# Reordering ScalarE's copies around the start of a blocked triangular inversion, with the convolution steps that fill it

## The chip, the cores and the metric

One core of a Trainium2 chip runs the whole kernel. The metric is the device time of one execution in microseconds (us), lower is better. The execution that was profiled is one of the three that give the time before.

## The reference

A two-layer network over an input of 4 x 256 tokens with 256 features: layer 0 is an attention with 16 heads and a mixture of experts, layer 1 is a gated delta-rule attention followed by a second feed-forward part. The change lies in layer 1's attention. What it must compute:

```python
qkv = einsum('bth,ch->btc', x, W_qkv)          # q, k: 16 heads; v: 32 heads, all of width 128
conv = sum(w[None, :, j:j+1] * padded[:, :, j:j+T] for j in range(4))   # causal, 4 taps
qkvc = silu(conv)                              # split into q, k, v; q and k normalised
beta, decay = sigmoid(b_raw), exp(-exp(A_log) * softplus(a_raw + dt_bias))
def step(state, inp):                          # over the 256 tokens
    state = state * d_t
    delta = (v_t - k_t @ state) * b_t
    state = state + outer(k_t, delta)
    return state, q_t @ state
y = o * silu(z); y = y * rsqrt(mean(y * y) + 1e-6) * norm_w
out = einsum('btv,ov->bto', y, W_out)
```

## The kernel before

Layer 1 takes 16 rounds (`loop`), one for each key head `i`, each with two value heads, v = 0 and v = 1. The recurrence over tokens is done in chunks of 128 tokens: per round there are 8 triangular 128 x 128 systems for each value head (4 batches x 2 chunks), and each is inverted.

The inversion (`invert`) doubles the size of its inverted blocks six times, at the levels 2, 4, 8, 16, 32, 64 (level numbers li = 0 to 5). It begins with a preparation: VectorE (DVE) sets up the first blocks in `TT[v]`, TensorE (PE) transposes them (L828), ScalarE (ACT) rounds the system matrix to bf16 (`Nb[v]`, L1154) and copies the transpose into `Tm[v]` (L1156). Then each level goes, for v = 0 and v = 1, through four engine steps:

1. PE `corner(li, v)` (L803) multiplies `Tm` and `Nb`. It waits for ACT's copies of the level before.
2. DVE takes the part wanted out of the bank into `Xp` (L1394).
3. PE `grow(li, v)` multiplies it with `TT` and `TT` with it (L813 and L817).
4. ACT copies both results back, into `Tm` (L1164) and `TT` (L1168).

PE's order is `corner(li, 0)`, `grow(li-1, 1)`, a filler, `grow(li, 0)`, `corner(li, 1)`, a filler, and so on.

Work of the round after this one fills the gaps of these levels. For the next key head PE makes four projections (c = 0 to 3, two halves h each, L732). ACT's `conv_in(c, h)` reads each half out of its bank twice: into `sil[c]` scaled by the last tap (L1099) and into `pre[c % 2]` (L1100). DVE's `conv` then does the three other taps (`conv_step`, L1337, one instruction of 128 x 1024 for both halves each), of which the first needs both halves of `pre`. PE runs the two halves of c = 0 just ahead of the inversion.

Every engine's order is written out by hand. An engine takes its instructions strictly in that order. `fill[li][v]` is a list of fillers for level `li` and value head `v`. On ACT it runs ahead of the two copies of that level and head, on DVE behind the `Xp` of that level and head. `start` and `begin` hold work at the beginning of the inversion. In the meantime GpSimd (POOL) works through a list of its own: it scales the round before's `y` (L1650), then for v = 0 and v = 1 writes `Rb[v]` (L1671) and `V[v]` (L1673), and then touches up `N` (L1679).

The last round (i = 15) has no next one and so no fillers of this kind.

Of the kernel before, what the change touches and what calls it, by code (L numbers as in the profile page):

```python
# [559 lines left out]
def layer1_phase(nc, xnT, acc, y, ident, tabs, a, norm_w, g_dram, psum, cleared):  # L560
# [9 lines left out]
    with ExitStack() as ctx:  # L570
# [520 lines left out]
        def _(act):  # L1091
# [55 lines left out]
                               scale=krec[:, 2 * b + 1:2 * b + 2]).then_inc(s["qk_done"], 1)  # L1147

            def invert(i, fill, start=()):
                for f in start:  # L1150
                    f()
                for v in range(2):
                    act.wait_ge(s["n_done"], i * 8 + 7 + v)
                    act.activation(Nb[v][:, :, :, :], N[v][:, :, 0:3:2, :], ACT.Copy).then_inc(s["nb_done"], 1)  # L1154
                    act.wait_ge(s["t1_ready"], i * 2 + v + 1)
                    act.activation(Tm[v][:, :, :], psum[5 + 2 * v][:, :].bitcast(BF16).rearrange("p (n t) -> p n t", n=8),  # L1156
                                   ACT.Copy).then_inc(s["t_done"], 1)
                for li, lv in enumerate(LEVELS):
                    for v in range(2):
                        for f in fill[li][v]:  # L1160
                            f()
                        if lv != LEVELS[-1]:
                            act.wait_ge(s["tn_ready"], i * 10 + 2 * li + v + 1)
                            act.activation(left(Tm[v][:, :, :], lv).rearrange("p n g w -> p (n g) w"),  # L1164
                                           psum[5 + 2 * v][:, :].rearrange("p (a w) -> p a w", w=lv),
                                           ACT.Copy).then_inc(s["t_done"], 1)
                        act.wait_ge(s["ttn_ready"], i * 12 + 2 * li + v + 1)
                        act.activation(right(TT[v][:, :, :], lv).rearrange("p n g w -> p (n g) w"),  # L1168
                                       psum[4 + 2 * v][:, :].rearrange("p (a w) -> p a w", w=lv),
                                       ACT.Copy).then_inc(s["tt_done"], 1)  # L1170
# [35 lines left out]
            def body(j, slot, i):  # L1206
                nxt = after(j, slot, i)
                first = isinstance(i, int) and i == 0
                if not first:
                    square_y(i - 1, 0)  # L1210
                copy_v(i, 0)
                tanh_z(i, 0)
                copy_v(i, 1)
                tanh_z(i, 1)
                if not first:
                    square_y(i - 1, 1)
                tanh_z(i, 2)
                copy_qk(i, 0)
                copy_qk(i, 1)
                tanh_z(i, 3)  # L1220
                copy_qk(i, 2)
                key_norm(i)
                if not first:
                    root_y(i - 1)
                copy_qk(i, 3)
                fill = [([], []) for _ in LEVELS]
                if nxt:
                    _, ns, ni = nxt
                    for c, h, li, half in ((0, 1, 0, 1), (1, 0, 1, 0), (1, 1, 1, 1), (2, 0, 3, 0), (2, 1, 3, 1)):
                        fill[li][half].append(lambda c=c, h=h: conv_in(ns, ni, c, (h,)))  # L1230
                if not first:
                    for v, (li, h) in enumerate(((2, 0), (2, 1))):
                        fill[li][h].append(lambda v=v: copy_y(i - 1, v))
                if nxt:
                    fill[5][0].append(lambda: tanh_in(ni, 0))
                    fill[5][1].append(lambda: tanh_in(ni, 1))
                invert(i, fill, [lambda: conv_in(ns, ni, 0, (0,))] if nxt else ())
                if first:
                    act.wait_ge(ev["f_var"], 1)
                    act.activation(f_std[:, :], f_std[:, :], ACT.Sqrt).then_inc(ev["f_std"], 1)  # L1240
                for v in range(2):
                    first_w(i, v, 0)
                if nxt:
                    conv_in(ns, ni, 3)
                    square(ni, 0)
                next_w(i, 0, 1)
                if nxt:
                    square(ni, 1)
                    batch_decays(ni, ns, 0)
                next_w(i, 0, 2)  # L1250
                if nxt:
                    tanh_in(ni, 2)
                    batch_decays(ni, ns, 1)
                for v in range(2):
                    round_r2(i, v)
                for v in range(2):
                    first_w(i, v, 1)
                if nxt:
                    batch_decays(ni, ns, 2)
                next_w(i, 1, 1)  # L1260
                if nxt:
                    tanh_in(ni, 3)
                next_w(i, 1, 2)
                if nxt:
                    batch_decays(ni, ns, 3)
# [63 lines left out]
        def _(dve):  # L1329
# [147 lines left out]
            def body(j, slot, i):  # L1477
                nxt = after(j, slot, i)
                dve.wait_ge(s["col_done"], i + 1)
                first = isinstance(i, int) and i == 0  # L1480
                if not first:
                    sum_y(i - 1, 0)
                gate_z(i, 0)
                gate_z(i, 1)
                matrices(i, slot, 0)
                gate_z(i, 2)
                matrices(i, slot, 1)
                if not first:
                    sum_y(i - 1, 1)
                    mean_y(1 - slot, i - 1)  # L1490
                matrices(i, slot, 2)
                matrices(i, slot, 3)
                fill = [([], []) for _ in LEVELS]
                mid, end = [[] for _ in range(6)], [[] for _ in range(6)]
                begin = [lambda: gate_z(i, 3)]
                if not first:
                    begin.append(lambda: inverse_y(i - 1))
                if nxt:
                    nj, ns, ni = nxt
                    cv = lambda c, *steps: (lambda: conv(ns, ni, c, steps))  # L1500
                    si = lambda c: (lambda: silu(ni, c))
                    begin.append(lambda: columns(nj, ns, ni))
                    for n, (li, h) in enumerate(((1, 0), (1, 1), (2, 0), (2, 1), (3, 0), (3, 1))):
                        fill[li][h].append(cv(n // 3, n % 3))
                if not first:
                    for n, (li, h) in enumerate(((4, 0), (4, 1), (5, 0), (5, 1))):
                        fill[li][h].append(lambda n=n: add_out(i - 1, n))
                if nxt:
                    fill[5][0].append(cv(2, 0))
                    fill[5][1].append(si(0))  # L1510
                    mid[0], end[0] = [si(1)], [cv(2, 1)]
                    mid[1], end[1] = [cv(2, 2)], [cv(3, 0)]
                    mid[2], end[2] = [cv(3, 1)], [cv(3, 2)]
                    mid[3], end[3] = [si(2)], [lambda: guard(ns, ni)]
                    mid[4] = [si(3)]
                if first:
                    fill[4][0].append(f_moments)
                invert(i, fill, begin)
                if first:
                    dve.wait_ge(ev["f_std"], 1)  # L1520
                    dve.reciprocal(f_rstd[:, :], f_std[:, :]).then_inc(ev["f_rstd"], 1)
                for c in range(2):
                    for a in range(3):
                        k = 3 * c + a
                        if first and k == 1:
                            f_scale()
                        if a:
                            update(i, c, a)
                        for f in mid[k]:
                            f()  # L1530
                        if a < 2:
                            for v in range(2):
                                left_over(i, v, c, a)
                        elif c == 0:
                            for v in range(2):
                                link(i, v)
                        for f in end[k]:
                            f()
                for v in range(2):
                    for h in range(2):  # L1540
                        gate_o(i, v, h)
                if nxt:
                    for v in range(2):
                        plain(v)
# [44 lines left out]
            for b in range(B):  # L1589
                c = slice(b * S, (b + 1) * S)  # L1590
# [247 lines left out]
```

## Time and profile before

| | |
|---|---|
| time before, median of 3 executions | 1806.56 us (1803.33 to 1809.62) |
| the profiled execution's own time | 1809.62 us |
| its span, first to last instruction | 1807.7 us |
| mean granted TensorE clock | 0.981 |
| busy: PE, DVE, ACT, POOL | 95%, 78%, 62%, 36% of the span |
| layer 1's rounds | from about 560 us to the end |

In the rows "PE" are matmuls, "PEld" are weight loads, L1168 is line 1168 of the kernel. A row of the timeline has the start in us from the span's beginning, the duration in us, engine, line, operation, what is written and read with shapes, how many instructions are merged into the row, and in brackets how long the engine sat idle before it and what ended that. The matmuls' ends are modelled. Where a row stands for one round, it is the round i = 8, whose inversion begins near 1237 us.

### The profile page before, as it was taken

The numbers are of one execution on the slowest core, as the hardware profiler recorded it, in microseconds if no ns is written. First come the engines' busy times: TensorE is split into PE (matmuls) and PEld (weight loads), VectorE is DVE, ScalarE is ACT, GpSimd is POOL, SyncE is SP. The second block draws the span as 40 slices with busy tenths as digits, with TensorE's granted clock in tenths as the row PEclk, the third lists the DMA queues.
The fourth block names the chain that finished last, engine by engine and source line by source line (L and its number), as shares of the span: only waits on it lengthen the run. The fifth ranks groups of instructions, "written<-read, shape, count | busy, mean of one in ns | idle before, by whom it ended". The sixth has DMA issues, their size and how long they took to land.

```text
span 1807.7 us, 34414 instructions
## 1 busy us (share of the span) xinstructions
PE 1708.7 (95%) x13208; PEld 1321.9 (73%) x13208; DVE 1415.2 (78%) x2421; ACT 1125.8 (62%) x2154; POOL 654.4 (36%) x474
## 2 busy tenths in 40 slices
PE   7899999999989987999999999999999999999986
PEld 5676766767665666787787787877877877878875
DVE  7888888888867368788878878888888788788853
ACT  3335353443434465778768768777787687787762
POOL 2222213122214053615516426336156164163340
PEclk9999999999998997999999999999999999999998
DMA  3111010101003200110110101101101101111000
GB/s 137 35 59 43 33 67 33 67 33 67 34 3 102 76 19 1 36 59 25 37 55 29 36 25 60 36 25 36 59 25 36 59 25 36 36 49 36 7 2 24
DMA packets 51448, 75.17 MB, mean 42 GB/s; under 512 B 3392, under 2 KB 41792, under 8 KB 51312
## 3 DMA queue, kind: packets, MB, share of 16 engines
q1 hardware_dynamic: 51312, 73.28, 12.5%
q8 instruction: 94, 1.54, 0.3%
q14 instruction: 42, 0.34, 0.1%
HBM read 72.03 MB, written 1.25 MB: 41 GB/s over the span
## 4 chain that ended last, share of the span: by engine, by line
PE 57%; DVE 10%; issue 2%; ACT 1%; DVEq 0%; ACTq 0%
PE bank L732 12%; PE bank L912 6%; PE bank L752 5%; DVE d_sil L1337 4%; PE bank L867 3%; PE bank L790 3%; PE bank L803 2%; PE bank L762 2%; PE bank L817 2%; PE bank L813 2%; PE bank L855 2%; PE bank L888 2%; DVE d_Rb L1410 2%; PE bank L890 2%; PE bank L889 2%
## 5 line engine op out<-in xcount | busy, mean ns | idle before, releaser
L1658 POOL TENSOR_TENSOR d_dec<-d_dec,d_qk 128x384 f32<-128x384 f32 x128 | 139.0, 1116 | 641.3 <-DVE d_N L1373 602.7
L1337 DVE SCALAR_TENSOR_TENSOR d_sil<-d_pre,d_w,d_sil 128x1024 f32<-128x1024 f32 x192 | 297.5, 1550 | 4.5 <-ACT d_pre L1100 4.2
L732 PE MATMUL bank<-xnT,d_w 128*128 128x512 f32 x480 | 243.2, 619 | 0.0
L189 PE MATMUL bank<-xnT,a_w 128*128 128x512 f32 x512 | 236.4, 595 | 0.0
L1394 DVE CAST_PREDICATED d_X<-tables_sb,bank 128x512 bf16<-128x512 int32 x192 | 134.3, 700 | 89.5 <-PE bank L803 76.3
L489 POOL TENSOR_TENSOR a_hidc<-a_hid,a_comb 128x512 f32<-128x512 f32 x32 | 44.4, 1388 | 294.9 <-DVE a_hid L336 294.9
L189 PEld LDWEIGHTS bank<-xnT,a_w 128*128 128x128 f32 x512 | 90.7, 192 | 78.7 <-issue 78.7
L1164 ACT ACTIVATE d_T<-bank 128x512 bf16<-128x512 f32 x160 | 100.2, 626 | 67.2 <-PE bank L813 64.7
L867 PE MATMUL bank<-d_W,d_N 128*128 128x128 f32 x1024 | 130.6, 281 | 2.0 <-DVE d_W L1415 1.9
L752 PE MATMUL bank<-d_w,xnT 128*128 128x256 f32 x512 | 130.0, 388 | 0.0
L912 PE MATMUL bank<-d_wo,d_yT 128*128 128x256 f32 x512 | 127.1, 393 | 0.9 <-ACT d_yT L1197 0.9
L508 ACT ACTIVATE a_sg<-a_sm 128x384 f32<-128x384 f32 x64 | 33.0, 515 | 151.3 <-DVE a_sm L341 151.3
L867 PEld LDWEIGHTS bank<-d_W,d_N 128*128 128x128 f32 x1024 | 123.0, 193 | 3.8 <-DVE d_W L1415 2.0
L1168 ACT ACTIVATE d_TT<-bank 128x512 bf16<-128x512 f32 x192 | 118.9, 619 | 2.9 <-PE bank L817 2.9
L481 POOL TENSOR_TENSOR a_qT<-a_rot_a,a_rot_b 128x512 f32<-128x512 f32 x64 | 81.4, 1271 | 99.7 <-DVE a_rot_b L325 99.7
L1410 DVE TENSOR_TENSOR d_Rb<-d_V,bank 128x512 bf16<-128x512 f32 x128 | 85.0, 683 | 38.1 <-PE bank L867 36.2
L732 PEld LDWEIGHTS bank<-xnT,d_w 128*128 128x128 f32 x480 | 80.3, 192 | 44.0 <-issue 44.0
L1644 POOL TENSOR_TENSOR d_dec<-d_dec,tables_sb 128x512 f32<-128x512 f32 x64 | 99.2, 1579 | 15.5 <-DMA d_dec<-decay_scratch 15.5
L912 PEld LDWEIGHTS bank<-d_wo,d_yT 128*128 128x128 f32 x512 | 93.7, 193 | 11.7 <-issue 1.2
L855 PE MATMUL bank<-d_Rb,d_TT 128*128 128x128 bf16 x768 | 76.0, 222 | 24.6 <-DVE d_Rb L1410 20.2
L1099 ACT ACTIVATE d_sil<-bank,d_w 128x512 f32<-128x512 f32 x128 | 90.2, 705 | 13.5 <-PE bank L984 12.7
L325 DVE SCALAR_TENSOR_TENSOR a_rot_b<-bank,a_w,tables_sb 64x512 f32<-64x512 f32 x128 | 96.0, 750 | 1.9
(211 smaller groups left out, 4358.4 us busy)
## 6 DMA issues: line engine op xcount, KB each, us to landing
d_dec<-decay_scratch SPq DMA_DIRECT2D x32, 512.0 KB, 5.8
a_w<-w SPq DMA_DIRECT2D x16, 897.0 KB, 4.6
d_w<-w SPq DMA_DIRECT2D x16, 776.0 KB, 4.7
a_comb<-comb_scratch SPq DMA_DIRECT2D x16, 512.0 KB, 5.5
d_dec<-decay_scratch SPq DMA_DIRECT2D x32, 256.0 KB, 6.2
d_wo<-w SPq DMA_DIRECT2D x16, 256.0 KB, 3.0
f_w<-w SPq DMA_DIRECT2D x8, 256.0 KB, 4.3
x_sb<-x SPq DMA_DIRECT2D x2, 512.0 KB, 4.4
```

The lines of the kernel that those rows point to most:

```text
L189: last = pe.matmul(psum[bank][:, :], wq(slot, part, k), xnT[:, k, half * HALF:(half + 1) * HALF], start=(k == 0), stop=(k == KT - 1))
L732: last = pe.matmul(psum[bank][:, :], cols(slot, (c * KT + k) * P, P), xnT[:, k, h * HALF:(h + 1) * HALF], start=(k == 0), stop=(k == KT - 1))
L752: last = pe.matmul(psum[n][:, q * 2 * P:(q + 1) * 2 * P], xnT[:, k, t * P:(t + 1) * P], cols(slot, OZ + k * 2 * P, 2 * P), start=(k == 0), ...
L855: last = pe.matmul(psum[4 + 2 * v][:, b * P:(b + 1) * P], TT[v][:, 2 * b + c, :], Rb[v][:, b, :], start=(a == 0 and b == 0), stop=(a == 2) ...
L867: last = pe.matmul(psum[5 + 2 * v][:, b * P:(b + 1) * P], N[v][:, b, 2 * c, :], Wv[v][:, b, c, :], start=True, stop=True)
L912: last = pe.matmul(psum[OUT_BANK[n]][:, q * D:(q + 1) * D], yT[v][:, t * P:(t + 1) * P], wo[slot][:, v, :], start=(v == 0), stop=(v == 1))
L1164: act.activation(left(Tm[v][:, :, :], lv).rearrange("p n g w -> p (n g) w"), psum[5 + 2 * v][:, :].rearrange("p (a w) -> p a w", w=lv), AC ...
L1168: act.activation(right(TT[v][:, :, :], lv).rearrange("p n g w -> p (n g) w"), psum[4 + 2 * v][:, :].rearrange("p (a w) -> p a w", w=lv), A ...
L1337: dve.scalar_tensor_tensor(sil[c][:, :, :], pre[c % 2][:, :, tap:tap + S], cols(slot, OC + 4 * c + tap, 1), sil[c][:, :, :], ALU.mult, ALU ...
L1394: dve.copy_predicated(left(Xp[lv][:, v], lv), mask.unsqueeze(1).broadcast_to([P, 8, 64]).rearrange("p n (g w) -> p n g w", w=lv), psum[4 + ...
L1410: dve.tensor_tensor(Rb[v][:, :, :], V[v][:, :, c, :], psum[5 + 2 * v][:, :].rearrange("p (b d) -> p b d", b=B), ALU.add).then_inc(s["r_don ...
L1658: pool.tensor_tensor(g, g, qk[b][:, :, :], ALU.mult).then_inc(s["p_done"], 1)
```

## The change

Three places are edited, one on ACT's inversion, one in ACT's list of fillers, one in DVE's. No instruction is added, removed or resized; none on PE, POOL or the DMA queue moves.

- ACT, beginning of the inversion: before, the order is `conv_in(0, half 0)`, `Nb[0]`, `Tm[0]`, `Nb[1]`, `Tm[1]`. After, it is `Nb[0]`, `Nb[1]`, `Tm[0]`, `Tm[1]`, `conv_in(0, half 0)`.
- ACT, fillers: `conv_in(0, half 1)` stood at level 0 between the copies of v = 0 and those of v = 1. After, it stands at level 0 ahead of the copies of v = 0, right behind half 0.
- DVE, fillers: the three taps of c = 0 stood behind the `Xp` of (level, v) = (1, 0), (1, 1) and (2, 0). After, they stand behind (0, 1), (1, 0) and (1, 1), and (2, 0) is empty. The taps of c = 1 stay at (2, 1), (3, 0) and (3, 1).

```diff
@@ ACT, invert
             def invert(i, fill, start=()):
-                for f in start:
-                    f()
                 for v in range(2):
                     act.wait_ge(s["n_done"], i * 8 + 7 + v)
                     act.activation(Nb[v][:, :, :, :], N[v][:, :, 0:3:2, :], ACT.Copy).then_inc(s["nb_done"], 1)
+                for v in range(2):
                     act.wait_ge(s["t1_ready"], i * 2 + v + 1)
                     act.activation(Tm[v][:, :, :], psum[5 + 2 * v][:, :].bitcast(BF16).rearrange("p (n t) -> p n t", n=8),
                                    ACT.Copy).then_inc(s["t_done"], 1)
+                for f in start:
+                    f()
                 for li, lv in enumerate(LEVELS):
@@ ACT, body
-                    for c, h, li, half in ((0, 1, 0, 1), (1, 0, 1, 0), (1, 1, 1, 1), (2, 0, 3, 0), (2, 1, 3, 1)):
+                    for c, h, li, half in ((0, 1, 0, 0), (1, 0, 1, 0), (1, 1, 1, 1), (2, 0, 3, 0), (2, 1, 3, 1)):
                         fill[li][half].append(lambda c=c, h=h: conv_in(ns, ni, c, (h,)))
@@ DVE, body
-                    for n, (li, h) in enumerate(((1, 0), (1, 1), (2, 0), (2, 1), (3, 0), (3, 1))):
+                    for n, (li, h) in enumerate(((0, 1), (1, 0), (1, 1), (2, 1), (3, 0), (3, 1))):
                         fill[li][h].append(cv(n // 3, n % 3))
```

## Rows read from the trace of the kernel before

**Rows 1.** The page's first part: busy time of each engine, share, instructions.

```profile
PE 1708.7 (95%) x13208; PEld 1321.9 (73%) x13208; DVE 1415.2 (78%) x2421; ACT 1125.8 (62%) x2154; POOL 654.4 (36%) x474
```

**Rows 2.** Two stretches of round 8: length, busy us of each engine, clock.

```profile
1238.30:1250.30 12.00, 11.24 (x170) 7.75 (x168) 9.40 (x12) 11.91 (x21) 11.84 (x8) 1.00 0.01 2
1250.30:1268.30 18.00, 18.00 (x201) 13.08 (x198) 15.03 (x17) 13.44 (x23) 12.62 (x9) 1.00 0.13 41
```

**Rows 3.** ACT's timeline: the copy into Tm[0] in the round before, 7.

```profile
1168.95 1.02 ACT L1156 ACTIVATE d_T<-bank 128x1024 bf16<-128x1024 bf16 x1
```

**Rows 4.** ACT's timeline of round 8, from the last q-k copy.

```profile
1236.92 0.36 ACT L1146 ACTIVATE d_qk<-bank,d_krec 128x128 f32<-128x128 f32 x1
...
1239.48 1.02 ACT L1156 ACTIVATE d_T<-bank 128x1024 bf16<-128x1024 bf16 x1
1240.41 1.05 ACT L1154 ACTIVATE d_Nb<-d_N 128x1024 bf16<-128x1024 f32 x1
1241.35 1.02 ACT L1156 ACTIVATE d_T<-bank 128x1024 bf16<-128x1024 bf16 x1
1242.42 0.60 ACT L1164 ACTIVATE d_T<-bank 128x512 bf16<-128x512 f32 x1
1242.91 0.59 ACT L1168 ACTIVATE d_TT<-bank 128x512 bf16<-128x512 f32 x1
1243.39 0.69 ACT L1099 ACTIVATE d_sil<-bank,d_w 128x512 f32<-128x512 f32 x1
1243.96 0.61 ACT L1100 ACTIVATE d_pre<-bank 128x512 f32<-128x512 f32 x1
1244.44 0.62 ACT L1164 ACTIVATE d_T<-bank 128x512 bf16<-128x512 f32 x1
```

**Rows 5.** PE's timeline of the same stretch, and one weight load's wait.

```profile
1240.20 0.61 PE L828 MATMUL bank<-d_identb,d_TT 128*128 128x128 bf16 x8
...
1243.62 0.31 PEld L803 LDWEIGHTS bank<-d_T,d_Nb 128*128 128x128 bf16 x8 [0.65 <-ACT d_T L1164]
1243.88 0.40 PE L813 MATMUL bank<-d_X,d_TT 128*128 128x64 bf16 x8
...
1250.35 0.67 PE L732 MATMUL bank<-xnT,d_w 128*128 128x512 f32 x1
```

**Rows 6.** DVE's timeline of round 8: Xp of (1,0) to (2,0), with taps between.

```profile
1244.20 0.73 DVE L1394 CAST_PREDICATED d_X<-tables_sb,bank 128x512 bf16<-128x512 int32 x1 [0.45 <-PE bank L803]
1244.83 1.30 DVE L1337 SCALAR_TENSOR_TENSOR d_sil<-d_pre,d_w,d_sil 128x1024 f32<-128x1024 f32 x1
1246.33 0.74 DVE L1394 CAST_PREDICATED d_X<-tables_sb,bank 128x512 bf16<-128x512 int32 x1 [0.20 <-PE bank L803]
1246.96 2.00 DVE L1337 SCALAR_TENSOR_TENSOR d_sil<-d_pre,d_w,d_sil 128x1024 f32<-128x1024 f32 x1
1248.88 0.68 DVE L1394 CAST_PREDICATED d_X<-tables_sb,bank 128x512 bf16<-128x512 int32 x1
1249.48 1.46 DVE L1337 SCALAR_TENSOR_TENSOR d_sil<-d_pre,d_w,d_sil 128x1024 f32<-128x1024 f32 x1
```

**Rows 7.** POOL's timeline of the same stretch.

```profile
1244.00 1.05 POOL L1671 TENSOR_TENSOR d_Rb<-d_V,d_knorm 128x512 bf16<-128x512 f32 x1
1245.12 2.76 POOL L1673 TENSOR_TENSOR d_V<-d_V,d_knorm 128x1024 f32<-128x1024 f32 x1
1247.84 2.02 POOL L1671 TENSOR_TENSOR d_Rb<-d_V,d_knorm 128x512 bf16<-128x512 f32 x1
```

**Rows 8.** Timeline of POOL and DVE in round 5, the first tap.

```profile
1032.31 1.90 POOL L1673 TENSOR_TENSOR d_V<-d_V,d_knorm 128x1024 f32<-128x1024 f32 x1
1032.40 2.89 DVE L1337 SCALAR_TENSOR_TENSOR d_sil<-d_pre,d_w,d_sil 128x1024 f32<-128x1024 f32 x1
```

**Rows 9.** The waits, 1237 to 1250.3 us: total, times, longest.

```profile
PEld bank L813 <- DVE d_X L1394: 1.5, 3, 0.8
```

**Rows 10.** Two stretches of round 0, columns as in group 2.

```profile
663.00:666.40 3.40, 1.25 (x37) 1.04 (x33) 3.40 (x4) 3.40 (x8) 3.37 (x4) 1.00 0.00 0
666.40:669.80 3.40, 2.76 (x26) 2.09 (x27) 3.29 (x4) 1.52 (x3) 3.40 (x4) 0.52 0.00 0
```

## The prediction

> **What bounds the kernel now.** I read the busy times first [rows 1]. PE is busy 95% of the span, so time that PE loses is likely to be time of the kernel, but the average does not say where it loses any. The change touches only the beginning of layer 1's inversion, so I went there. ACT's copy into `Tm[0]` comes at 1168.95 in round 7 [rows 3] and at 1239.48 in round 8 [rows 4]: a round takes 70.53 us, and what is worked out for round 8 counts for each round that has a next one, 15 in all.
>
> The busy time by stretches comes next [rows 2]. In the first 12.00 us PE is busy 11.24, ACT 11.91 and POOL 11.84. In the 18.00 us behind them PE is busy for all 18.00. The reader is to see two regimes. First comes a relay of PE, DVE and ACT in which ACT has no free time. Then PE has its fillers and sets the pace. PE takes its list in order, so the later it begins that second part, the later it ends it: a delay at 1250.3 passes through whole, and nothing behind it waits for anything but this chain. The question is therefore when the projection at 1250.35 [rows 5] starts after the change.
>
> **ACT's part of the change.** Before, the convolution copies stand where ACT would otherwise wait. The end of the q-k copy is 1236.92 + 0.36 = 1237.28, and `Tm[0]` comes at 1239.48 [rows 4]; half 0 and `Nb[0]` fill these 2.2 us. Half 1 stands between the copies of v = 0 and v = 1, while PE turns the first into the operand of the second.
>
> Now the new order, step by step. `Nb[0]` and `Nb[1]` fit into the 2.2 us, because the step from one 128x1024 copy to the next is 1.07 us or less [rows 4]. `Tm[0]` is not earlier, since it was already waiting for PE's transpose; I take 1239.48. `Tm[1]` needs the second transpose, which ends at 1240.20 + 0.61 = 1240.81 [rows 5], so it starts at 1240.84 instead of 1241.35. That is the whole gain, 0.5 us, and it is worth nothing: the product that reads `Tm[1]` stands behind `grow(0, 0)` on PE, which keeps its place. Then both halves follow, each a `sil` and a `pre` copy. From the rows, a 1024 copy takes a step of 0.93, `sil` 0.57, `pre` 0.48 [rows 4]. Half 0 begins at 1241.77, half 1 at 1242.83, and the copies of level 0, v = 0 at 1243.89 (`Tm`) and 1244.37 (`TT`), against 1242.42 and 1242.91. So **+1.47 us** on the first link of the relay.
>
> That this link is on the path is shown by PE: the load of `corner(1, 0)` had been idle 0.65 us for exactly these copies, and starts 0.12 after `TT`'s end [rows 5]. After the change `TT` ends near 1244.97, and this product starts near 1245.1.
>
> The next link gives a little back. `grow(0, 1)` (L813) follows 0.23 behind `corner(1, 0)` on PE and takes 0.40 [rows 5], and ACT copies its result at once: 1245.12 + 0.23 + 0.40 + 0.03 = 1245.78, against 1244.44 [rows 4], **+1.34 us**. In between ACT is idle about 0.9 us, since the work that stood in this gap was done ahead. The idle times of this and of the wait for `Tm[1]`, about 0.4, are the sum that ACT loses. As it was busy 11.91 of 12.00 [rows 2], it can't make them up. +1.34 is the lower bound for a round.
>
> **DVE's part.** The taps may now start sooner by the list, but the first needs both halves of `pre`, and these end near 1243.41 + 0.61 = 1244.02. Before, the second half ended at 1243.96 + 0.61 = 1244.57, and the tap started at 1244.83, behind the `Xp` of (1, 0) [rows 6]. So the tap is ready about 0.8 us sooner. It meets POOL, though.
>
> What the rows show of DVE and POOL together: a tap alone takes 1.30, but 2.00 at 1246.96 and 1.46 at 1249.48 [rows 6]. In round 5 a tap that started 0.09 us behind a `V` scaling of POOL's took 2.89, and that scaling 1.90 [rows 8]. In round 8 the tap had started first, took 1.30, and the scaling took 2.76 [rows 7]. Whichever is first runs at full speed, and the other waits for it. The `Xp` copies, which read a bank, take 0.68 to 0.74 against any of this [rows 6].
>
> The Trainium skill, page "SBUF — State Buffer", section "Who interferes with whom", says the same of a pair of ports: a VectorE instruction with two SBUF inputs and a GpSimd instruction that reads SBUF exclude each other for the whole instruction. This case's trace differs from "the whole" by a tail: the tap of 1244.83 began 0.22 us before POOL's L1671 ended at 1245.05 and took its 1.30 all the same. By the rule to the letter the first tap would wait until 1245.05, by the row until about 1244.85.
>
> After the change the first tap wants to start near 1244.06, and POOL's L1671 starts at 1244.00 [rows 7]; nothing ahead of POOL changes, so it keeps that time. The tap is second by 0.06 us, waits until about 1244.85 and ends near 1246.13. This is the end it had before, 1244.83 + 1.30. From there POOL and the taps take turns as before: the second tap ends near 1248.96, the third near 1250.94 [rows 6]. **The taps gain nothing, but each stands ahead of an earlier `Xp`.** The `Xp` of (1, 0), ready at 1245.7 by ACT's delay, comes at 1246.05 instead of 1244.20. The `Xp` of (1, 1) comes behind the second tap at 1248.88 instead of 1246.33. The `Xp` of (2, 0) comes behind the third at 1249.48 + 1.46 - 0.07 = 1250.87 instead of 1248.88: **+1.99 us**. PE's `grow(2, 0)` waits for it, then come `corner(2, 1)` and the projection of 1250.35, which starts at 1252.34. ACT's own chain, at +1.34 and later, does not reach this.
>
> The empty place at (2, 0) lets the next `Xp` go without a tap ahead of it, which would give some back if PE still waited for DVE. From the projection on PE is busy without a break [rows 2], so there is nothing to give back.
>
> **The sum.** 15 rounds x 1.99 = 29.9 us. Round 15 has no fillers, and its `Tm[1]` gains nothing by the reason above: 0. The order of nothing else changes. The profiled execution's own time was 1809.62 (span 1807.7, the rest lies around it), which would make 1839.5; it lies 3.06 above the median, 1806.56, so the forecast for the median is **1836**. Bounds: if the collisions with POOL fall away, +1.34 x 15 = 20.1, 1827. If instead one of the three taps loses a turn of POOL's as in round 5, 2.89 - 1.30 = 1.59 [rows 6, 8], and all of it comes on top of ACT's delay, a round loses 1.34 + 1.59 = 2.93, in all 44, and the time is 1850. I take 1.99, which follows from the rows' own turns.
>
> **The rivals.**
>
> *Faster: DVE's head start counts.* In the relay PE's loads of L813 waited 1.5 us in three times for DVE, the longest 0.8 being the first, ahead of which nothing moves [rows 9]. If the taps really ran in DVE's idle time, the other 0.7 could be won: 0.7 x 15 = 10.5, 1796. It decides if ACT's pair of halves costs nothing, which means that PE must not be waiting for the level 0 copies. The 0.65 idle ahead of L803 speaks against it [rows 5].
>
> *No change: the delay is taken up.* If there was hidden slack in PE's 18.00 us (the ends of matmuls are modelled), 2 us in a round could vanish and the time stays at 1807. It would need PE, DVE and ACT all to have slack there; PE's row speaks against it [rows 2].
>
> *Much slower: PE's clock.* In round 0 PE was busy 1.25 of 3.40 us and in the next 3.40 the granted clock was 0.52, that is mostly 1.2 instead of 2.4 GHz [rows 10]. After the change PE would lose 0.76 + 1.99 of the same 14 us in every round. If that lowered the clock once in each, up to half of such a 3.40 stretch, 1.7 us, comes on top: 1836 + 25 = 1861. Against it: PE would still be busy some 80% there, far from 1.25 of 3.40. The Trainium skill, page "TensorE: Matmul & The Clock Gate", section "What's actually happening", has it that the gate opens by recent activity and half rate is the state at rest; this trace agrees with its 0.52 behind an idle stretch.
>
> **How the numbers follow.** The forecast case, a loss of 1.3 to 2.9 us in a round by the two mechanisms, gets 0.80. The clock gets 0.07, no change 0.05, faster 0.08. Something this kernel's measurement can tell from no change is 0.3%, 5.4 us. The forecast's ends are 1827 and 1850; with the case of a partly absorbed delay, 10 us, the range is 1816 to 1850. It leaves out the clock and the two cases below it, 2 in 10. Faster 0.08, within 0.3% 0.05, slower 0.87.
>
> **What would show it.** In the trace after: `TT` of level 0, v = 0 about 4.9 us behind `Tm[0]` instead of 3.43; a new idle time of ACT near 0.9 us ahead of the next L1164, ended by PE's L813; the first tap at 4.6 us behind `Tm[0]`, with a duration near 2.1; the `Xp` of (2, 0) 11.4 us behind `Tm[0]` instead of 9.4; a round of 72.5 us. I am wrong if the round is unchanged though `TT` is late (slack that the rows hide), or if the first tap comes ahead of POOL and the turns fall otherwise (then it is 1.3 to 2.3 in a round).

## The result, and the profile after

| | before | after |
|---|---|---|
| median of 4 executions each | 1805.94 us (1803.33 to 1809.62) | 1837.31 us (1835.96 to 1837.99) |
| the profiled execution's own time | 1809.62 us | 1838.02 us |
| its span | 1807.7 us | 1835.3 us |
| mean granted TensorE clock | 0.981 | 0.981 |

The kernel before was executed a fourth time for this comparison, so its median is 1805.94 here. The kernel became slower by a ratio of 1.0173, 95% interval 1.0161 to 1.0185. All engines do the same work in as many instructions. The page's first part, after (before in [rows 1]):

```profile
PE 1714.4 (93%) x13208; PEld 1321.7 (72%) x13208; DVE 1428.6 (78%) x2421; ACT 1127.8 (61%) x2154; POOL 651.2 (35%) x474
```

DVE's busy time grew by 13.4 us though it does nothing more: a DVE instruction that waits for POOL counts as busy. The 192 taps alone took 312.9 us instead of 297.5. ACT's busy time grew by 2.0 us and PE's by 5.7, of a span that is 27.6 longer. What grew is time in which somebody waits.

The two regimes of [rows 2], in round 8 of the kernel after, same columns:

```profile
1251.30:1265.24 13.94, 11.60 (x171) 7.77 (x169) 10.91 (x12) 12.36 (x22) 13.78 (x8) 1.00 0.01 2
1265.24:1283.30 18.06, 18.06 (x201) 13.15 (x198) 14.76 (x16) 13.20 (x23) 10.60 (x9) 1.00 0.14 40
```

The relay takes 13.94 us instead of 12.00 (the stretches begin 1.15 and 1.18 us ahead of `Tm[0]` and end where the projection starts), with PE busy 11.60 us of it against 11.24. In the second part PE is busy throughout, as before. The clock stays at 1.00 in both.

ACT's timeline after, the copies into `Tm[0]` of rounds 7 and 8 first:

```profile
1179.97 1.02 ACT L1155 ACTIVATE d_T<-bank 128x1024 bf16<-128x1024 bf16 x1 [0.32 <-PE bank L828]
```

```profile
1252.45 1.02 ACT L1155 ACTIVATE d_T<-bank 128x1024 bf16<-128x1024 bf16 x1 [0.32 <-PE bank L828]
1253.81 1.02 ACT L1155 ACTIVATE d_T<-bank 128x1024 bf16<-128x1024 bf16 x1 [0.34 <-PE bank L828]
1254.73 0.68 ACT L1099 ACTIVATE d_sil<-bank,d_w 128x512 f32<-128x512 f32 x1
1255.30 0.60 ACT L1100 ACTIVATE d_pre<-bank 128x512 f32<-128x512 f32 x1
1255.78 0.70 ACT L1099 ACTIVATE d_sil<-bank,d_w 128x512 f32<-128x512 f32 x1
1256.35 0.62 ACT L1100 ACTIVATE d_pre<-bank 128x512 f32<-128x512 f32 x1
1256.82 0.63 ACT L1165 ACTIVATE d_T<-bank 128x512 bf16<-128x512 f32 x1
1257.30 0.64 ACT L1169 ACTIVATE d_TT<-bank 128x512 bf16<-128x512 f32 x1
1258.75 0.60 ACT L1165 ACTIVATE d_T<-bank 128x512 bf16<-128x512 f32 x1 [0.82 <-PE bank L813]
```

A round is 1252.45 - 1179.97 = 72.48 us, against 70.53 [rows 3, 4]: +1.95. The `TT` copy of level 0, v = 0 stands 4.85 us behind `Tm[0]`, before 3.43. ACT now waits three times, 0.32, 0.34 and 0.82 us, where it had waited not at all [rows 4]. PE waits for the late copy, its weight load 2.11 us instead of 0.65 [rows 5], and then the relay goes on:

```profile
1258.05 0.31 PEld L803 LDWEIGHTS bank<-d_T,d_Nb 128*128 128x128 bf16 x8 [2.11 <-ACT d_T L1165]
1258.08 0.40 PE L803 MATMUL bank<-d_T,d_Nb 128*128 128x64 bf16 x8 [1.31 <-ACT d_TT L1169]
...
1265.24 1.53 PE L732 MATMUL bank<-xnT,d_w 128*128 128x512 f32 x3
```

Then DVE and POOL in the same round (before in [rows 6, 7]; the line numbers are one higher):

```profile
1257.00 2.06 DVE L1338 SCALAR_TENSOR_TENSOR d_sil<-d_pre,d_w,d_sil 128x1024 f32<-128x1024 f32 x1 [0.29 <-ACT d_pre L1100]
1258.98 0.72 DVE L1395 CAST_PREDICATED d_X<-tables_sb,bank 128x512 bf16<-128x512 int32 x1
1259.60 2.29 DVE L1338 SCALAR_TENSOR_TENSOR d_sil<-d_pre,d_w,d_sil 128x1024 f32<-128x1024 f32 x1
1261.81 0.72 DVE L1395 CAST_PREDICATED d_X<-tables_sb,bank 128x512 bf16<-128x512 int32 x1
1262.43 1.44 DVE L1338 SCALAR_TENSOR_TENSOR d_sil<-d_pre,d_w,d_sil 128x1024 f32<-128x1024 f32 x1
1263.80 0.68 DVE L1395 CAST_PREDICATED d_X<-tables_sb,bank 128x512 bf16<-128x512 int32 x1
```

```profile
1256.93 1.04 POOL L1672 TENSOR_TENSOR d_Rb<-d_V,d_knorm 128x512 bf16<-128x512 f32 x1
1258.05 2.76 POOL L1674 TENSOR_TENSOR d_V<-d_V,d_knorm 128x1024 f32<-128x1024 f32 x1
1260.77 2.02 POOL L1672 TENSOR_TENSOR d_Rb<-d_V,d_knorm 128x512 bf16<-128x512 f32 x1
```

The reader is to count from `Tm[0]`. Before, the three taps ended at 6.65, 9.48 and 11.46; after, they end at 6.61, 9.44 and 11.42. POOL's three rows stand at 4.48, 5.60 and 8.32, before at 4.52, 5.64 and 8.36. So the taps, put one place ahead in DVE's list, are done no sooner. The `Xp` copies behind them moved instead: (1, 0) from 4.72 to 6.53, (1, 1) from 6.85 to 9.36, (2, 0) from 9.40 to 11.35.

Two chains end at the projection, and the prediction's working followed only the one over DVE to its end: `Xp` of (2, 0), `grow(2, 0)`, `corner(2, 1)`. The other runs over ACT. In the kernel's code `project` waits for c = 2 on `yt_done` too, since its bank must first be read out by `copy_y` (L1197), a filler of ACT's ahead of its copies of (2, 0). In the kernel before, that copy and `corner(2, 1)` stand so:

```profile
1249.40 0.81 ACT L1197 ACTIVATE d_yT<-bank,norm_w_sb 128x512 f32<-128x512 f32 x1
1250.09 0.40 PE L803 MATMUL bank<-d_T,d_Nb 128*128 128x64 bf16 x8
```

The copy ends at 1250.21, and the projection of 1250.35 [rows 5] starts 0.14 behind it and 0.26 behind `corner(2, 1)`. In the kernel after it starts 0.23 behind `corner(2, 1)` (1265.01 and 1265.24), and the copy had ended 0.53 earlier, at 1264.71. So before the change the two chains were level within about 0.03 us: what delays either of them delays the projection, and what speeds up only one gains nothing. This explains several of the rounds below.

### The profile page after: what moved, and what is told of

Its sections match the earlier page's. It is cut to its first block, busy times and chain, and to the rows that moved or that the text cites. A ratio compares the mean times of both kernels' runs of the same rounds, so it can differ in the third digit from the quotient of the medians.

```text
span 1835.3 us, 34414 instructions
## 1 busy us (share of the span) xinstructions
PE 1714.4 (93%) x13208; PEld 1321.7 (72%) x13208; DVE 1428.6 (78%) x2421; ACT 1127.8 (61%) x2154; POOL 651.2 (35%) x474
## 4 chain that ended last, share of the span: by engine, by line
PE 52%; DVE 12%; issue 4%; ACT 3%; DVEq 0%; ACTq 0%
PE bank L732 9%; PE bank L912 6%; PE bank L752 5%; DVE d_sil L1338 5%; PE bank L867 3%; PE bank L790 3%; PE bank L762 2%; PE bank L855 2%; DVE d_X L1395 2%; PE bank L888 2%; DVE d_Rb L1411 2%; PE bank L817 2%; PE bank L889 2%; PE bank L890 2%; PE bank L777 2%
## 5 line engine op out<-in xcount | busy, mean ns | idle before, releaser
L1338 DVE SCALAR_TENSOR_TENSOR d_sil<-d_pre,d_w,d_sil 128x1024 f32<-128x1024 f32 x192 | 312.9, 1630 | 10.3 <-ACT d_pre L1100 10.0
L1645 POOL TENSOR_TENSOR d_dec<-d_dec,tables_sb 128x512 f32<-128x512 f32 x64 | 109.5, 1740 | 16.2 <-DMA d_dec<-decay_scratch 16.2
L803 PE MATMUL bank<-d_T,d_Nb 128*128 128x64 bf16 x1536 | 77.6, 194 | 31.2 <-ACT d_TT L1169 31.1
L803 PEld LDWEIGHTS bank<-d_T,d_Nb 128*128 128x128 bf16 x1536 | 62.9, 98 | 59.7 <-ACT d_T L1165 46.7
```

The costliest lines, as they stand in the source:

```text
L803: last = pe.matmul(psum[4 + 2 * v][:, n * 64:(n + 1) * 64], Nb[v][:, n // 2, n % 2, :], left(Tm[v][:, :, :], lv)[:, n], start=True, stop=True)
L1338: dve.scalar_tensor_tensor(sil[c][:, :, :], pre[c % 2][:, :, tap:tap + S], cols(slot, OC + 4 * c + tap, 1), sil[c][:, :, :], ALU.mult, ALU ...
```

## The experiments

Each was timed beside the kernel before on the same chip. "Round" is the time from `Tm[0]` in round 7 to `Tm[0]` in round 8 of the profiled execution, "Xp(1,0)" and "Xp(2,0)" are their starts behind `Tm[0]` of round 8.

| kernel | median, us | before beside it | ratio, 95% interval | round | Xp(1,0) | Xp(2,0) |
|---|---|---|---|---|---|---|
| before | | | | 70.53 | 4.72 | 9.40 |
| after | 1837.31 | 1805.94 | 1.0173 (1.0161 to 1.0185) | 72.48 | 6.53 | 11.35 |
| ScalarE's edits alone | 1826.99 | 1805.49 | 1.0113 (1.0096 to 1.0130) | 71.87 | 6.19 | 10.51 |
| taps alone | 1837.97 | 1805.49 | 1.0177 (1.0160 to 1.0194) | 72.47 | 6.52 | 11.34 |
| ScalarE's beginning alone | 1824.24 | 1805.49 | 1.0097 (1.0080 to 1.0114) | 71.74 | 5.12 | 10.50 |
| half 1 alone | 1821.89 | 1805.08 | 1.0090 (1.0073 to 1.0107) | 71.72 | 5.61 | 10.48 |
| taps one place later | 1808.44 | 1805.49 | 1.0012 (1.0002 to 1.0021) | 70.75 | 4.71 | 9.53 |
| before, short V | 1805.77 | 1805.58 | 0.9998 (0.9988 to 1.0007) | 70.54 | 4.71 | 8.79 |
| after, short V | 1824.73 | 1805.58 | 1.0099 (1.0082 to 1.0115) | 71.87 | 6.57 | 10.53 |
| beginning alone, short V | 1812.18 | 1805.08 | 1.0040 (1.0025 to 1.0054) | 70.93 | 5.12 | 9.60 |
| before, POOL's order | 1814.79 | 1805.58 | 1.0052 (1.0035 to 1.0069) | 70.92 | 4.71 | 9.11 |
| after, POOL's order | 1825.95 | 1805.58 | 1.0103 (1.0086 to 1.0120) | 71.87 | 6.55 | 10.69 |

### ScalarE's edits alone, and the taps alone

The first has both hunks on ACT and DVE's old list, the second is the kernel before with

```diff
-for n, (li, h) in enumerate(((1, 0), (1, 1), (2, 0), (2, 1), (3, 0), (3, 1))):
+for n, (li, h) in enumerate(((0, 1), (1, 0), (1, 1), (2, 1), (3, 0), (3, 1))):
```

> Both of ScalarE's edits, VectorE's taps as in the kernel before. Theory (the round loses by ScalarE's late level 0 copies, and 0.6 us more only because each tap now stands ahead of an earlier Xp): the first tap stands behind the Xp of (1,0) again, ScalarE's chain alone sets the pace, so 1.3 to 1.4 us in a round, 1.34 x 15 = 20 us, about 1826 us; in the trace the TT copy of level 0, v=0 comes 4.85 us behind Tm[0], the Xp of (2,0) at about 10.6. Rival A (the taps alone cost the time, ScalarE's order is free): 1806. Rival B (ScalarE's order costs everything, the taps nothing): 1837, as with all three edits.

> VectorE's edit alone, ScalarE as in the kernel before. Theory: the first tap stands ahead of the Xp of (1,0) but must wait for the second half of pre, which ends 5.1 us behind Tm[0], then for GpSimd's scaling of Rb, so it ends near 6.6 and holds back an Xp that was ready at 4.7; the taps end at 6.6, 9.5 and 11.5 as in both kernels, and the Xp of (2,0) comes at 11.4: 1.9 to 2.0 us in a round, about 1836, as much as all three edits, so the costs of the edits do not add. Rival (costs add: all three cost 31 us, ScalarE's edits 20 of it, so the taps about 11): 1817. Rival (an earlier place is a gain as long as ScalarE's order is kept): below 1803.

Measured: 1826.99 and 1837.97, both as the theory had it. The edits on ACT alone cost 1.34 us in a round, the late copies of level 0. Their delay comes down ACT's own list to `copy_y`. Round 8, whose `Tm[0]` is at 1246.14:

```profile
1257.43 0.77 ACT L1198 ACTIVATE d_yT<-bank,norm_w_sb 128x512 f32<-128x512 f32 x1
1257.86 0.40 PE L803 MATMUL bank<-d_T,d_Nb 128*128 128x64 bf16 x8
1258.34 0.67 PE L732 MATMUL bank<-xnT,d_w 128*128 128x512 f32 x1
```

The projection starts 0.14 behind the end of this copy, at 12.20 us behind `Tm[0]` instead of 10.87 (+1.33), while `corner(2, 1)`, 0.48 ahead of it, would have let it start sooner (0.23 behind, as in the kernel after). The first tap lost a turn here too: it began at 6.82, took 1.78, and the `Xp` of (1, 1) came at 8.52. This stayed hidden behind ACT's chain.

The taps alone cost as much as all three edits, 1.94. DVE's timeline of the taps alone, round 8, whose `Tm[0]` is at 1251.53:

```profile
1256.64 1.48 DVE L1337 SCALAR_TENSOR_TENSOR d_sil<-d_pre,d_w,d_sil 128x1024 f32<-128x1024 f32 x1 [0.86 <-ACT d_pre L1100]
1258.05 0.72 DVE L1394 CAST_PREDICATED d_X<-tables_sb,bank 128x512 bf16<-128x512 int32 x1
1258.67 2.30 DVE L1337 SCALAR_TENSOR_TENSOR d_sil<-d_pre,d_w,d_sil 128x1024 f32<-128x1024 f32 x1
```

DVE stands idle 0.86 us for `pre`, with an `Xp` in its list behind the tap whose product PE had ready in time for 4.72. From 6.53 on the `Xp` copies and the taps of this kernel and of the kernel after start at the same times to 0.02 us. The costs are not added (1.34 and 1.94 make 1.94), since both delays reach the same projection, and the later sets the time. The late copies of ACT are covered by the taps in the kernel after. What part of the 1.94 is the wait for `pre` and what part POOL's turns was not measured for the taps alone.

### ScalarE's beginning alone

Only the first of the three edits is made: ACT's order is `Nb[0]`, `Nb[1]`, `Tm[0]`, `Tm[1]`, half 0. Half 1 and the taps keep their places.

> Only the beginning on ScalarE is changed (Nb, Nb, Tm, Tm, then half 0), half 1 stays between the copies of v=0 and v=1 of level 0, the taps stay as in the kernel before. By ScalarE's chain alone the level 0 copies come 0.4 to 0.5 us late, which would be 0.45 x 15 = 7 us, 1813. By the turns that VectorE and GpSimd take, the Xp of (1,0) would then end behind the start of GpSimd's scaling of V (5.6 us behind Tm[0]), the first tap would lose that turn as in round 5 of the kernel before, take 2.9 instead of 1.3, and a round would lose 1.1 to 1.6 us: 1823 to 1830. I expect the second.

Measured: 1824.24, a round 1.21 us longer. The chain on ACT is late by 0.38 only (the `TT` copy at 3.81 instead of 3.43), so most of the loss is elsewhere. DVE and POOL in round 8:

```profile
1249.64 0.73 DVE L1395 CAST_PREDICATED d_X<-tables_sb,bank 128x512 bf16<-128x512 int32 x1 [0.86 <-PE bank L803]
1250.27 2.85 DVE L1338 SCALAR_TENSOR_TENSOR d_sil<-d_pre,d_w,d_sil 128x1024 f32<-128x1024 f32 x1
1253.04 0.72 DVE L1395 CAST_PREDICATED d_X<-tables_sb,bank 128x512 bf16<-128x512 int32 x1
```

```profile
1250.14 1.90 POOL L1674 TENSOR_TENSOR d_V<-d_V,d_knorm 128x1024 f32<-128x1024 f32 x1
```

Half a microsecond decides a turn. POOL's scaling of V starts at 1250.14, the tap at 1250.27; the tap takes 2.85 and the scaling its 1.90. In the kernel before, the tap was 0.29 ahead and the scaling took 2.76. Of the tap's 1.55 us more, and the 0.40 by which its `Xp` was late, 1.10 reach the `Xp` of (2, 0): some 0.3 fall into the idle time that DVE had ahead of the `Xp` of (1, 1), and 0.56 come back at the second tap, which now takes 1.44 instead of 2.00. The projection starts 1.07 late (11.94 instead of 10.87), and another 0.1 is lost behind it, where the `Xp` of (2, 1) is late as well.

### Half 1 alone

```diff
-for c, h, li, half in ((0, 1, 0, 1), (1, 0, 1, 0), (1, 1, 1, 1), (2, 0, 3, 0), (2, 1, 3, 1)):
+for c, h, li, half in ((0, 1, 0, 0), (1, 0, 1, 0), (1, 1, 1, 1), (2, 0, 3, 0), (2, 1, 3, 1)):
```

> Only the copies of half 1 are moved ahead of the level 0 copies of v=0; the beginning on ScalarE and the taps stay as before. By ScalarE's chain alone: the TT copy comes 1.05 us later, and without a filler the next link gives 0.1 back, 0.95 us in a round, 1820. By the turns with GpSimd the first tap also comes behind the start of the V scaling and is held, as in the run with only the beginning changed, whose round lost 1.21 us: 1.1 to 1.35 in a round, 1822 to 1826. I expect the second.

Measured: 1821.89 and 1.19 us in a round. The round is in the range expected, the time just under it. The `TT` copy is late by 0.86, not 1.05. The first tap starts at 6.24 and takes 2.33, as expected held by the V scaling. A copy that is late by 0.4 (the beginning alone) and one that is late by 0.86 (half 1 alone, `TT` at 4.29) cost the same 1.2 us, because both lose the same turn and their `Xp` of (1, 1) comes at 8.5 in either.

### The V scalings cut short

In three kernels POOL's scaling of V does one column in 128, and V stays unscaled but for these:

```diff
-pool.tensor_tensor(V[v][:, :, :, :], V[v][:, :, :, :], scale, ALU.mult).then_inc(s["vb_done"], 1)
+pool.tensor_tensor(V[v][:, :, :, 0:1], V[v][:, :, :, 0:1], scale[:, :, :, 0:1], ALU.mult).then_inc(s["vb_done"], 1)
```

> The kernel before with GpSimd's two V scalings cut to one column in 128 of each head (V stays unscaled but for these columns; no other work is left out). It measures what these scalings cost the taps where the taps stand now. Theory: the taps of 7.5 and 10.0 us behind Tm[0] no longer wait 0.7 and 0.2 us for GpSimd, and the Xp of (2,0) comes up to 0.6 us sooner, but ScalarE's chain and PE's fillers leave 0 to 0.3 us of that in a round: 1801 to 1806.

> The kernel after with the same cut. Theory (1.34 us of a round is ScalarE's chain and 0.6 is the taps held by GpSimd's scalings): the 0.6 falls away, the Xp of (2,0) comes at 10.4 to 10.6 us behind Tm[0] instead of 11.35, and a round lasts about as long as with ScalarE's edits alone: 1822 to 1828, that is 20 to 23 us above the kernel before with the same cut. Rival (GpSimd has no part in it, the taps are late by VectorE's own work): about 31 us above it, 1833 to 1837.

> Only ScalarE's beginning changed, as in the run that lost 1.21 us in a round, with GpSimd's two V scalings cut to one column in 128 of each head (V stays unscaled but for these; nothing else left out). Theory (of these 1.21 us, 0.4 are ScalarE's chain and the rest the turn that the first tap lost to the V scaling): 0.35 to 0.45 us in a round stay, 5 to 7 us above the kernel before, 1811 to 1813, with the first tap at 1.3 instead of 2.9. Rival (the lost turn is hidden, the chain cost 1.21 by itself): 1824.

Measured: 1805.77, 1824.73 and 1812.18, all three in the theory's ranges, though the second lies 19.0 us above the first where 20 to 23 was expected, and the third 7.1 above the kernel before where 5 to 7 was. With no V scaling to meet, the kernel after loses 71.87 - 70.54 = 1.33 us in a round, the same as ACT's edits alone, and the beginning alone loses 0.40 instead of 1.21. DVE in round 8 of the kernel after with the short V:

```profile
1252.35 2.09 DVE L1338 SCALAR_TENSOR_TENSOR d_sil<-d_pre,d_w,d_sil 128x1024 f32<-128x1024 f32 x1 [0.29 <-ACT d_pre L1100]
1254.36 0.72 DVE L1395 CAST_PREDICATED d_X<-tables_sb,bank 128x512 bf16<-128x512 int32 x1
1254.98 1.61 DVE L1338 SCALAR_TENSOR_TENSOR d_sil<-d_pre,d_w,d_sil 128x1024 f32<-128x1024 f32 x1
1256.51 0.72 DVE L1395 CAST_PREDICATED d_X<-tables_sb,bank 128x512 bf16<-128x512 int32 x1
1257.13 1.26 DVE L1338 SCALAR_TENSOR_TENSOR d_sil<-d_pre,d_w,d_sil 128x1024 f32<-128x1024 f32 x1
```

The first tap, held by the scaling of Rb, still takes 2.09. The second takes 1.61 instead of 2.29 and the third 1.26 instead of 1.44, so the `Xp` of (2, 0) comes 0.82 us sooner. The round gains only 0.61 of it, as then ACT's chain is the later one: the projection starts at 12.20, as with ACT's edits alone. One expectation for the beginning alone was not met in its detail: its first tap took 2.13, not 1.3, as the scaling of Rb for v = 1 had moved up into its place. Its time fell as expected all the same, since the `Xp` of (2, 0) at 9.60 was soon enough for ACT's chain, late by 0.40, to set the projection.

In the kernel before, the short V brings the `Xp` of (2, 0) from 9.40 to 8.79 and the round gains nothing, 70.54. PE in round 8 of it (`Tm[0]` at 1234.49):

```profile
1244.81 0.40 PE L803 MATMUL bank<-d_T,d_Nb 128*128 128x64 bf16 x8
1245.36 0.67 PE L732 MATMUL bank<-xnT,d_w 128*128 128x512 f32 x1
```

`corner(2, 1)` comes 0.29 sooner (10.32 instead of 10.61), but the projection stays at 10.87, as `copy_y` ends at 10.72 as before. This is no slack that a later `Xp` could use: in the kernel before, the two chains are level, and in the kernel after the `Xp` of (2, 0) is late by 1.95 and the round with it by 1.95.

### POOL's list in another order

Both scalings of Rb, then the touch-up of N, and the scalings of V last; the waits on `vb_done` are counted to match.

```diff
 for v in range(2):
     pool.wait_ge(s["v_done"], i * 4 + 2 * v + 2)
     pool.tensor_tensor(Rb[v][:, :, :], V[v][:, :, 0, :], scale[:, :, 0, :], ALU.mult).then_inc(s["vb_done"], 1)
-    pool.wait_ge(s["vb_done"], i * 4 + 2 * v + 1)
-    pool.tensor_tensor(V[v][:, :, :, :], V[v][:, :, :, :], scale, ALU.mult).then_inc(s["vb_done"], 1)
...
+for v in range(2):
+    pool.wait_ge(s["vb_done"], i * 4 + 2)
+    pool.tensor_tensor(V[v][:, :, :, :], V[v][:, :, :, :], scale, ALU.mult).then_inc(s["vb_done"], 1)
```

(`...` stands for the touch-up of N; the changed waits of PE and DVE are left out.)

> The kernel before with GpSimd's list in another order: both scalings of Rb, the touch-up of N, and only then the two scalings of V (all work done, the waits on vb_done follow the new order). The short touch-ups, 0.6 us each, then stand beside the taps instead of the scalings of 1.9. Theory: a tap waits 0.6 us at most, and a round gains what the short V gains, 0 to 0.3 us: 1801 to 1806. Rival (the scalings only meet other work of VectorE later on): 1806 to 1812.

> The kernel after with that order of GpSimd's list, nothing left out. Theory: as with the short V, the 0.6 us falls away and ScalarE's 1.34 stays: 1824 to 1830. Rival (GpSimd has no part in it): 1837.

Measured: on the kernel after, 1825.95, as expected: without leaving any work out, the 0.6 us in a round is given back. On the kernel before, 1814.79, a miss, and slower than even the rival said. Its DVE and POOL rows in round 8 (`Tm[0]` at 1240.40):

```profile
1250.11 1.64 DVE L1337 SCALAR_TENSOR_TENSOR d_sil<-d_pre,d_w,d_sil 128x1024 f32<-128x1024 f32 x1
1251.67 0.68 DVE L1394 CAST_PREDICATED d_X<-tables_sb,bank 128x512 bf16<-128x512 int32 x1
1252.27 2.92 DVE L1337 SCALAR_TENSOR_TENSOR d_sil<-d_pre,d_w,d_sil 128x1024 f32<-128x1024 f32 x1
1255.11 0.68 DVE L1394 CAST_PREDICATED d_X<-tables_sb,bank 128x512 bf16<-128x512 int32 x1
```

```profile
1252.21 4.73 POOL L1682 TENSOR_TENSOR d_V<-d_V,d_knorm 128x1024 f32<-128x1024 f32 x2
```

The scaling was not avoided, but met one level later: it starts at 1252.21, the tap at 1252.27, and this tap takes 2.92. The projection still starts at 10.86, but the `Xp` of (3, 0) behind this tap comes at 14.71 instead of 14.22, and PE's `grow(3, 0)` has to wait for it: the round is 0.39 longer, 5.8 us in all, which fits the profiled execution (1811.36). The three others of this kernel took 1814.28 to 1817.36. What they have in addition is open, as no trace of one was taken.

### The taps one place later

```diff
-for n, (li, h) in enumerate(((1, 0), (1, 1), (2, 0), (2, 1), (3, 0), (3, 1))):
+for n, (li, h) in enumerate(((1, 1), (2, 0), (2, 1), (3, 0), (3, 1), (4, 0))):
```

> The kernel before with the six taps one place later instead of earlier: (1,1), (2,0), (2,1), (3,0), (3,1), (4,0). Theory: a tap ahead of an Xp on which PE waits is what costs, so later places cost nothing and the Xp of (2,0) comes up to 0.6 us sooner; ScalarE's chain and PE's fillers allow 0 to 0.3 us of it in a round: 1802 to 1807. Rival (VectorE is short of time in these levels, so that taps put off come back as a wait at levels 3 to 5): slower than 1812.

Measured: 1808.44, 0.12% slower (0.02 to 0.21), beyond the range expected though below the rival's. The first tap, now at 7.48, finds POOL at work already and takes 2.13 (`Tm[0]` at 1240.26):

```profile
1247.73 2.13 DVE L1337 SCALAR_TENSOR_TENSOR d_sil<-d_pre,d_w,d_sil 128x1024 f32<-128x1024 f32 x1
```

```profile
1245.89 1.90 POOL L1673 TENSOR_TENSOR d_V<-d_V,d_knorm 128x1024 f32<-128x1024 f32 x1
1247.74 1.04 POOL L1671 TENSOR_TENSOR d_Rb<-d_V,d_knorm 128x512 bf16<-128x512 f32 x1
```

It waits for the end of the V scaling and for the whole scaling of Rb behind it. So the `Xp` of (2, 0) comes at 9.53, not sooner than 9.40, and that of (3, 0) at 14.53 instead of 14.22. The kernel before has its taps where they fall best among POOL's turns, as far as these two neighbours show. No kernel tried beats it.

## Why the prediction was right

The forecast was 1836 us, the measurement 1837.31. The delay over DVE from which the forecast is added up is the one that was measured. Two things were not right, an upper bound that is too wide and a chain that is not followed to its end; the sum uses neither. Step by step:

- **A delay at the projection passes through whole: right.** In the second stretch PE is busy for all 18.06 us, before for all 18.00, in as many instructions, and the round is longer by what the projection is late: 12.79 us behind `Tm[0]` instead of 10.87, +1.92, round +1.95.
- **ACT's chain, +1.47 and +1.34: right.** Measured 4.85 - 3.43 = +1.42 for `TT`, and for the next link 6.30 - 4.96 = +1.34, with 0.82 us of idle time ahead of it (0.9 forecast). ACT's edits alone cost 1.34 in a round.
- **`Tm[1]` sooner is worth nothing: right as far as seen.** It starts 0.5 us sooner, and the `Xp` that depends on it stands at 3.52, before at 3.53.
- **The first tap second to POOL by 0.06 us, then the old turns: right.** It was second by 0.07 (1257.00 and 1256.93) and took 2.06. The three taps end within 0.04 us of where they ended before. The `Xp` of (2, 0) came at 11.35, forecast 11.39. That the V scalings are the cause of the part beyond 1.34 is shown by the short V and by POOL's other order, which both bring the kernel after back to 71.87 us a round.
- **The path to the projection: one chain of two.** The working named `Xp` of (2, 0), `grow(2, 0)` and `corner(2, 1)`, and called ACT's chain, at +1.34 or more, too early to matter. For the kernel after this holds: `copy_y` ended at 12.26, which by the 0.14 seen elsewhere would allow the projection at 12.40, and it started at 12.79. But the working did not say where ACT's chain meets PE behind level 0. It is at this same projection, over `yt_done`, and it is what makes +1.34 the cost of ACT's edits alone.
- **The two mechanisms: not a sum.** The working takes the larger, 1.99, and not 1.34 plus something, which is right. It does not say that ACT's edits are not needed for it. The taps alone give 1.94 by themselves, by the wait for the second half of `pre` and POOL's turns.
- **The upper bound, a lost turn on top of ACT's delay (+2.93): too wide.** It adds two delays in full. Lost turns were seen in round 8 with ACT's beginning alone, half 1 alone and ACT's edits alone, and these rounds lost 1.21, 1.19 and 1.34 us. With the beginning alone 0.40 is ACT's chain, and of the tap's 1.55 us about half was given back, in idle time of DVE and by the shorter second tap. With ACT's edits alone the lost turn was hidden whole.
- **The sum, 15 x 1.99 = 29.9 us.** Round 8 measured 1.95. The profiled executions differ by 28.4 (1838.02 and 1809.62), since one round of before had been longer already: in round 5 its first tap had lost a turn [rows 8], and the round had taken 71.72. In the kernel after it takes 72.47 like the others. The medians differ by 31.4, as the profiled execution of before was the slowest of its four. That is 2 us more than 15 x 1.95 = 29.3, and these are not explained: the executions near the median left no trace. So the change was forecast 1.5 us too small, and the forecast lies within 1.3 us of the time with some luck.
- **The rivals.** Faster needed ACT's halves to be free; alone they cost 21.5 us. No change needed slack behind the projection; there is none. The clock stayed at 1.00 in both regimes of round 8, with PE busy 11.60 of 13.94 us, and 0.981 over the span in both kernels.
- **The rule on the shared ports.** By the section "Who interferes with whom" of the Trainium skill's page "SBUF — State Buffer", the second instruction waits for the whole of the first. The trace agrees but for the tail: the scaling of Rb ended at 1256.93 + 1.04 = 1257.97, and the tap, 1.28 to 1.30 long when alone, had ended at 1259.06, so by this estimate it began near 1257.77, 0.2 us before that end.

## What to carry to other kernels

In an ordered list, an instruction moved ahead "into the idle time" stands in front of everything behind it: look at when its inputs are ready, not at when its engine is free, and whether what it now precedes is on the path. Fillers that cover a neighbour's latency are lost as cover when they are gathered in one place: here ACT had 0.82 us of idle time where a filler had stood. Where VectorE and GpSimd work at the same time, follow the starts of both to 0.1 us, since a shift of 0.40 us cost a turn of 1.55 here; and when two delays run into the same instruction, test each alone before adding them. Where two chains end at the same instruction at the same time, a gain on one is worth nothing and a loss on either is paid whole: look in the code for every wait of that instruction, as one that is just met shows no idle time.

## What the runs showed of the hardware

- The order of start alone decides between a tap and a scaling: with the tap 0.29 us ahead, 1.30 and 2.76 us; with it 0.13 behind, 2.85 and 1.90. The two together take about 3.0 us in either order.
- This holds for the touch-ups of N too, in a small way: beside them taps took 1.64 us in round 8 of the kernel before, and 1.72 and 1.64 in the kernel after, instead of 1.30.
- The delay is not proportional to what causes it. Level 0 copies of ACT late by 0.38 and by 0.86 us both made the round 1.2 us longer, and without the long scaling the first of them costs 0.40.
